# Spare PSUM banks for probability transposes, split layernorm scalings and a last store from another queue

## The edit

The transposes of the first pair put chunk 1 into bank 7, those of pairs 28 to 30 put chunk 1 into bank 0 (pair 30 also puts chunk 4 into bank 2), and those of the last pair go round three banks, not two. The waits of TensorE are changed to match. The layernorm scalings of two of the sequences are done two tiles to a step; the other two sequences keep four. ScalarE's queue stores the very last tile.

```diff
-    for at, phase, b, stages in ((2, 1, 1, (0, 2)), (5, 1, 3, (0, 2)),
-                                 (NP + 3, 2, 0, (0, 1, 2)), (3 * NP + 3, 2, 2, (0, 1, 2))):
-        for i, stage in enumerate(stages):
-            NORM_STEPS[at + i] = (norm_of(phase, b), b, stage)
+    ALL, LOW, HIGH = range(TB), range(TB // 2), range(TB // 2, TB)
+    for at, phase, b, stages in ((2, 1, 1, ((0, ALL), (2, ALL))),
+                                 (5, 1, 3, ((0, ALL), (2, LOW), (2, HIGH))),
+                                 (NP + 3, 2, 0, ((0, ALL), (1, LOW), (1, HIGH), (2, LOW), (2, HIGH))),
+                                 (3 * NP + 3, 2, 2, ((0, ALL), (1, ALL), (2, ALL)))):
+        for i, (stage, tiles) in enumerate(stages):
+            NORM_STEPS[at + i] = (norm_of(phase, b), b, stage, tiles)
...
-        T_BANK = [PT[0], PT[1], SCORE[2], SCORE[3], PT[0], PT[1]]
-        T_BANK_LAST = [PT[0], PT[1], PT[0], PT[1], PT[0], PT[1]]
+        def t_banks(g):
+            if g == 0:
+                return [PT[0], ZT, SCORE[2], SCORE[3], PT[0], PT[1]]
+            if g == G - 1:
+                return [PT[0], PT[1], MISC, PT[0], PT[1], MISC]
+            if g >= G - 4:
+                return [PT[0], MISC, SCORE[2], SCORE[3], SCORE[1] if g == G - 2 else PT[0], PT[1]]
+            return [PT[0], PT[1], SCORE[2], SCORE[3], PT[0], PT[1]]
...
-            for m in range(MB):
-                sp.wait_ge(resid_done, resids(1, E - 1) + m)
-                sp.dma_start(tile_of(out_dram, E - 1, m), tile_of(x_res, E - 1, m)).then_inc(out_done, 16)
+            sp.wait_ge(resid_done, resids(1, E - 1))
+            sp.dma_start(tile_of(out_dram, E - 1, 0), tile_of(x_res, E - 1, 0)).then_inc(out_done, 16)
...
             ffn(1)
+            act.wait_ge(resid_done, resids(1, E - 1) + 1)
+            act.dma_start(tile_of(out_dram, E - 1, 1), tile_of(x_res, E - 1, 1)).then_inc(out_done, 16)
...
                 if g >= 1:
                     pe.wait_ge(s_masked, g * CPP + CPP)
+                    if g == 1:
+                        pe.wait_ge(v_side_read, 1)
+                    if g == G - 3:
+                        pe.wait_ge(misc_free, G - 3)
                     transposes(*before(b, p, 1), 1)
...
-                    for k in (4, 5):
-                        pe.wait_ge(pt_evac[k % 2], (g - 1) * 3 + 1)
-                        transposes(*before(b, p, 1), k)
+                    if g < G - 1:
+                        pe.wait_ge(pt_evac[0], (g - 1) * 3 + 1)
+                    transposes(*before(b, p, 1), 4)
+                    if 1 < g < G - 3:
+                        pe.wait_ge(pt_evac[1], (g - 1) * 3 + 1)
+                    transposes(*before(b, p, 1), 5)
...
-            for k in range(2, 6):
-                pe.wait_ge(pt_evac[k % 2], (G - 1) * 3 + k // 2)
-                transposes(B - 1, NP - 1, k)
+            transposes(B - 1, NP - 1, 2)
+            pe.wait_ge(pt_evac[0], (G - 1) * 3 + 1)
+            transposes(B - 1, NP - 1, 3)
+            pe.wait_ge(pt_evac[1], (G - 1) * 3 + 1)
+            transposes(B - 1, NP - 1, 4)
+            pe.wait_ge(pt_evac[0], (G - 1) * 3 + 2)
+            transposes(B - 1, NP - 1, 5)
```

More of the change, by code:

```diff
@@ L658, in evac_pt @@
                 h, c = k // 3, k % 3
-                bank = (T_BANK if g < G - 1 else T_BANK_LAST)[k]
+                bank = t_banks(g)[k]
                 act.copy(probT[:, p % 2, h, PT_AT[c]:PT_AT[c] + PT_WIDTH[c]], bank[:, 0:PT_WIDTH[c]]).then_inc(pt_evac[1], 1)
@@ L724, in norm_stats, with norm_once, norm_twice @@
                                   ALU.mult, ALU.add).then_inc(var_ready, 1)
-            def norm_once(n, b):
+            def norm_once(n, b, tiles=ALL):
                 slot = n % NSLOT
                 dve.wait_ge(rstd_ready, scaled(n))
-                for t in range(TB):
+                for t in tiles:
                     dve.tensor_scalar(tile(x_norm, b, t), tile(x_res, b, t), mean_var[:, slot, t, 0:1],
                                       st_rstd[:, slot, t:t + 1], ALU.subtract, ALU.mult).then_inc(normed_once, 1)
-            def norm_twice(n, b):
+            def norm_twice(n, b, tiles=ALL):
                 slot = n % NSLOT
                 dve.wait_ge(rstd_ready, scaled(n))
-                for t in range(TB):
+                for t in tiles:
                     dve.tensor_scalar(tile(x_norm2, b, t), tile(x_res, b, t), mean_var[:, slot, t, 0:1],
@@ L999, in step @@
                 if norm:
-                    n, nb, stage = norm
+                    n, nb, stage, tiles = norm
                     if stage == 0:
@@ L1007, in step @@
                     if stage == 1:
-                        norm_once(n, nb)
+                        norm_once(n, nb, tiles)
                     if stage == 2:
-                        norm_twice(n, nb)
+                        norm_twice(n, nb, tiles)
                 if g >= 2:
```

## What the kernel has to compute

```python
x = x + 0.5 * ffn(layernorm(x), ...)
x = x + attn(layernorm(x), ...)
x = x + 0.5 * ffn(layernorm(x), ...)

# ffn: layernorm again, a dense layer added to x, then 8 experts on their own rows
x_attn = layernorm(x) @ attn_w + attn_b + x
g = x_attn.reshape(2, 8, 128, 128)
h = gelu(einsum('metd,edf->metf', g, w1) + b1)
y = einsum('metf,efd->metd', h, w2) + b2
out = gelu(y @ next_w + next_b)

# attn: layernorm again, 16 heads, causal softmax
q, k, v = x @ W_q + b_q, x @ W_k + b_k, x @ W_v + b_v
pattern = softmax(where(causal, q k^T / 8, -inf))
attn_out = einsum('bhqk,bkhe->bqhe', pattern, v) @ W_o + b_o
```

## Where the time went without the edit

| what | before |
|---|---|
| median of 3 runs | 408.14 us (407.9 to 408.49) |
| the profiled execution | 407.47 us, span 405.7 us |
| TensorE busy | 396.0 us (98%), granted clock 0.999 |
| VectorE busy | 303.2 us (75%) |
| ScalarE busy | 295.7 us (73%) |
| GpSimd busy | 265.2 us (65%) |
| chain that ended last | TensorE 83%, VectorE 7%, GpSimd 4%, ScalarE 3% |

### One profiled run, no edit

One profiled execution on the slowest core, in us unless ns is written; L12 is line 12 of the kernel. 1 busy time (PEld: TensorE's weight loads), 2 busy tenths in 40 slices (PEclk: granted clock), 3 DMA queues, 4 the chain that ended last, 5 costly groups with the idle time before them and its releaser, 6 DMA issues.

```text
span 405.7 us, 8306 instructions
## 1 busy us (share of the span) xinstructions
PE 396.0 (98%) x2831; PEld 305.2 (75%) x2831; DVE 303.2 (75%) x1027; ACT 295.7 (73%) x827; POOL 265.2 (65%) x352
## 2 busy tenths in 40 slices
PE   6999989999999999999999999999999999999997
PEld 6889877777777877667777777777777776679886
DVE  5879588989988479998784887888749998553332
ACT  3555799887788577888883889888758879833564
POOL 5365169998999848989874889888835866511000
PEclk9999999999999999999999999999999999999999
DMA  7992000000000000000000000000052000001521
GB/s 203 267 259 78 2 1 2 2 1 2 2 0 2 0 2 2 2 1 2 1 2 2 0 2 1 2 2 0 3 139 71 2 0 2 2 0 42 147 74 52
DMA packets 23171, 13.93 MB, mean 34 GB/s; under 512 B 7069, under 2 KB 20954, under 8 KB 23130
## 3 DMA queue, kind: packets, MB, share of 16 engines
q1 hardware_dynamic: 22976, 13.34, 12.4%
q10 hardware_dynamic: 154, 0.07, 0.1%
HBM read 12.35 MB, written 1.05 MB: 33 GB/s over the span
## 4 chain that ended last, share of the span: by engine, by line
PE 83%; DVE 7%; POOL 4%; ACT 3%; SPq 1%; DMA 1%; issue 0%; DVEq 0%; ACTq 0%
PE bank L1322 15%; PE bank L1306 14%; PE bank L1293 14%; PE bank L1150 7%; PE bank L1161 6%; PE bank L1063 6%; PE bank L1064 4%; PE bank L1065 4%; PE bank L1340 4%; DVE prob L945 2%; ACT prob L650 2%; POOL prob L463 2%; PE bank L1331 2%; PE bank L1177 2%; PE bank L1136 1%; PE bank L1083 1%
## 5 line engine op out<-in xcount | busy, mean ns | idle before, releaser
L463 POOL TENSOR_TENSOR prob<-prob,row_rec 128x384 f32<-128x384 f32 (+3 forms) x256 | 176.2, 721 | 58.6 <-DVE row_rec L952 58.4
L650 ACT ACTIVATE prob<-prob,neg_max 128x128 f32<-128x128 f32 (+3 forms) x256 | 140.2, 549 | 30.0 <-DVE neg_max L945 30.0
L945 DVE CUSTOM_DVE_ANT_0 prob<-bank,mask 128x128 f32<-128x128 f32 (+3 forms) x256 | 109.4, 483 | 26.4 <-PE bank L1293 25.7
L1306 PE MATMUL bank<-ident,prob 128*128 128x128 f32 x640 | 85.8, 273 | 1.3 <-ACT probT L660 0.7
L1306 PEld LDWEIGHTS bank<-ident,prob 128*128 128x128 f32 x640 | 74.9, 141 | 14.4 <-ACT probT L660 1.5
L1322 PE MATMUL bank<-probT,v_sb 128*64 128x256 f32 (+3 forms) x512 | 76.0, 439 | 0.0
L961 DVE COPY probT<-bank 128x512 f32<-128x512 f32 (+1 forms) x96 | 56.2, 596 | 23.1 <-PE bank L1306 20.9
L1322 PEld LDWEIGHTS bank<-probT,v_sb 128*64 128x64 f32 x512 | 33.9, 136 | 42.8 <-issue 38.2
L660 ACT COPY probT<-bank 128x512 f32<-128x512 f32 (+1 forms) x96 | 48.3, 510 | 13.6 <-PE bank L1306 11.5
L650 ACT ACTIVATION_READ_ACCUMULATOR prob<-prob,neg_max 128x1 f32 x256 | 47.8, 187 | 0.0
L1293 PE MATMUL bank<-k_hi,q_lo 64*128 64x128 f32 (+3 forms) x256 | 44.8, 345 | 1.0 <-DVE q_lo L875 1.0
(11 more groups left out here) (123 smaller groups left out, 643.4 us busy)
## 6 DMA issues: line engine op xcount, KB each, us to landing
w_sb<-in_L_ffn_w SPq DMA_DIRECT2D x32, 256.0 KB, 5.3
out_x<-x_res SPq DMA_DIRECT2D x7, 128.0 KB, 1.9
x_res<-in_L_attn_resid_stream SPq DMA_DIRECT2D x2, 256.0 KB, 5.1
probT<-in_L_attn_W_q SPq DMA_DIRECT2D x1, 512.0 KB, 6.9
probT<-in_L_attn_W_k SPq DMA_DIRECT2D x1, 512.0 KB, 8.8
probT<-in_L_attn_W_v SPq DMA_DIRECT2D x1, 512.0 KB, 7.7
wo<-in_L_attn_W_o SPq DMA_DIRECT2D x1, 512.0 KB, 7.1
bv_row<-in_L_attn_b_v SPq DMA_DIRECT2D x1, 512.0 KB, 8.0
```

Of the source, the lines that this page charges most:

```text
L463: pool.tensor_tensor(chunk, chunk, row_rec[:, p % 2, s:s + 1].broadcast_to([P, P * (qi + 1)]), ALU.mult).then_inc(prob_ready, 1)
L650: act.activation(chunk, chunk, ACT.Exp, bias=neg_max[:, p % 2, s:s + 1], scale=-1.0, accum_out=row_sum[:, p % 2, s:s + 1]).then_inc(exp_do ...
L945: dve.tensor_tensor_reduce(prob[:, p % 2, h, Q_AT[qi]:Q_AT[qi] + w], src, mask[:, S - w:S], -SCALE, BIG, ALU.add, ALU.min, neg_max[:, p % ...
L1306: ins = pe.transpose(bank[:, at + (qi - key) * P:at + (qi - key + 1) * P], prob[:, p % 2, h, Q_AT[qi] + key * P:Q_AT[qi] + (key + 1) * P], ...
```

## Expected

TensorE, busy 98% of the span, was taken to bound the kernel, so only gaps in its row could be won. Terms of -0.5, -0.7, -0.4 and -0.2 us sum to -1.8, taken as -1.6: 406.5 us, range 405.9 to 407.5.

## Timing with the edit

The kernel now needs 0.53% less time.

The kernel with the change takes 405.67 us (median of 6 runs, 405.2 to 406.49) against 408.14 us before (6 runs). The ratio is 0.9947 with a 95% interval of 0.9935 to 0.9959, so it is faster by 1.7 to 2.7 us. The profiled execution took 405.2 us, its span 403.4 us, before 407.47 and 405.7 us.

A forecast was written before the change was run, and what follows sets the result against it.

The forecast's parts named there:

- discount: Whole sum: some of the 1.8 us is given back to waits just behind, so 1.6 us is taken.
- Halved scalings: Steps 6 and 12: halving shortens TensorE's waits of 0.31 and 0.50 us for VectorE's query split; -0.7 us.
- a doubt whether step 6 would close quite: Step 6: its gap may not close quite, since the queries must still pass ScalarE.
- more than either gap: Steps 6 and 12: halving takes about 0.96 us off VectorE's chain, more than either gap of 0.31 and 0.50 us.
- Entry: Step 1: with bank 7, the last two transposes lose their 0.53 us wait for ScalarE's copy; -0.5 us.
- Exit: Steps 29 to 31 gain nothing; a third bank nearly ends the last pair's 0.32 and 0.18 us waits; -0.4 us.
- Last store: Kernel end: idle ScalarE issues the last store at once, not second behind SyncE's first; -0.2 us.

## Review

### Why the prediction was right in direction and too small

Forecast were 406.5 us, 1.6 us less than before, from 1.8 us of gaps less a discount. Measured were 405.67 us, 0.2 us under the lower end of the range that was given; by the ratio 0.9947 the kernel is 1.7 to 2.7 us faster. The main cause is the one forecast: TensorE is the engine that binds, and the change closes breaks in its row. No engine works faster; the busy times are the same, and between the two traces 2.21 us of waiting are gone, 1.02 us by the halved scalings, 0.95 to 0.96 us by the banks and 0.23 us by the last store. Each part put alone into the kernel before shows the same amount in its trace, to 0.01 us. The medians differ by 2.47 us; what lies beyond the 2.21 us is within the scatter of the runs.

What was too small is the price of the gaps. The forecast took the idle time shown in front of an instruction and shaved some terms, which made 1.8 us; the gaps that closed came to 0.76 + 1.02 + 0.48 + 0.23 = 2.49 us. The terms, one by one:

- **Halved scalings (VectorE's, ahead of the split of the queries that steps 6 and 12 end on), forecast 0.7 us, measured 1.02 us.** This is the term that was mis-sized most. With the halving put alone into the kernel before, it took 406.66 against 407.85 us, and steps 6 and 12 fell from 9.26 and 9.52 to 8.88 us, the length of the other steps with the same work (7, 11 and 13 to 16 among them). The forecast took the idle times in front of the first score matmul, 0.31 and 0.50 us, and a doubt whether step 6 would close quite. Counted from start to start of TensorE's own instructions the gaps were 0.38 and 0.64 us, and both closed to nothing.
- **That a gap caps the gain** was forecast ("more than either gap") and holds: with three scalings left in place and one moved, the relief was 0.58 us and not the 1.15 us of two moved (forecast 0.96), yet steps 6 and 12 lasted 8.88 and 8.94 us, so 0.96 of the 1.02 us were still won.
- **Entry, forecast 0.5 us, measured 0.48 us net, but by two errors that cancel: that is luck.** The wait for a bank cost 0.76 us and not 0.53, as the start times show; and step 2 gave back 0.28 us, of which this term had nothing. There the third pair of score chunks waits for ScalarE's copy of chunk 3, second in its queue. With that copy put first, step 2 lasted 8.91 us and not 9.18.
- **Exit, forecast 0.4 us, measured 0.48 us.** As forecast, the freer banks brought nothing for the pairs ahead of the last, where the split queries and ScalarE's copies come last. The third bank for the last pair brought all of it: from its last twelve transposes' first weight load to the dense layer's it is 1.31 us in place of 1.79. With the banks alone the kernel took 406.71 against 407.85 us.
- **Last store, forecast 0.2 us, measured 0.23 us in the traces.** ScalarE issues 0.03 us after the last residual, while SyncE had to end its first issue. The store moved alone took 407.93 against 407.85 us, with an interval of about 0.4 us each way, so no time shows this term; the tail behind the last matmul does, 3.18 to 3.19 against 3.42 to 3.43 us.
- **The discount of 0.2 us for waits just behind** was about right: one such wait came, the 0.28 us of step 2, and the forecast did not say where. The other steps gave back 0.04 us in all. From step 14 to step 30 all traces last 162.39 or 162.40 us, and from the last pair's dense layer to the last matmuls 46.27 us in each: what was won early arrives at the end in full.

The Trainium skill, in "Perfetto Trace Analysis", section "Optimization Strategy", advises to look for the gaps on the engine that binds and for the semaphore that ends each. The traces agree: five places in TensorE's row, -0.76, +0.28, -0.38, -0.64 and -0.48 us, and the store behind it, -0.23 us, make up 2.21 of the 2.27 us between the spans. The opening note of that page says that matmul busy time is a bad metric of how close a kernel is to its limit, because matmuls are pipelined. No run here tests that; what the runs do show is that the idle time between such matmuls misleads too, for it came out 0.07 to 0.23 us below what the gap cost.

The Trainium skill says in "Trainium Kernel Development and Optimization", section "Key Constraints", that issuing DMAs from several engines saves only the issue time of the sequencer. The traces agree: from the residual's end to the end of the issue 0.70 us became 0.41 us, and the store's landing took 1.6 us from ScalarE's queue and 1.7 us from SyncE's.

### What to carry to other kernels

Where TensorE is saturated, price a gap by the distance between two instruction starts on that engine, against the same pair in a step that has no gap; the idle column leaves part of it out. Then look one wait further: ask which copy, in which engine's queue, the next instruction but one needs, since a freed wait may only move there. Moving work off a chain pays until the gap is closed and not beyond, so move the least that covers it.

### What the runs showed of the hardware that was not expected

A step of TensorE that was left alone repeats to 0.02 us from trace to trace, but for one step in one trace that is 0.04 us longer (13 of the 32 steps last 8.87 or 8.88 us in all seven traces), while the time up to step 0 varies from 50.52 to 51.37 us. So a term of 0.3 us is read from two traces by stretches, where ten timed runs leave it open.

The four scalings behind GpSimd's power did not take equal times. By the start of the next instruction, two took 0.70 us, three 1.27 or 1.28 us and four 1.85 us, so the third and the fourth cost 0.57 to 0.58 us each and the first two 0.35. The traces show what goes with it: GpSimd runs four operations beside them, which scale rows of the probabilities and start within 0.1 us of the four. By line, in step 6 before (durations in ns least/median/most, first and last start):

```profile
L739 DVE TENSOR_SCALAR x_norm<-x_res,mean_var,st_rstd x4: 422/542/650, 106.1 to 107.4; 128x128 f32<-128x128 f32 x4
...
L463 POOL TENSOR_TENSOR prob<-prob,row_rec x4: 399/506/613, 106.1 to 107.4; 128x128 f32<-128x128 f32 x2, 128x256 f32<-128x256 f32 x2
```

The scalings are all of one size, and each lasts about as long as the operation of GpSimd beside it, 0.42 to 0.44 us beside the two small ones and 0.65 us beside the two large ones. In step 13 before, GpSimd is done at 176.46 us, as the second of the four scalings ends; the first two lasted 0.67 and 0.65 us and the last two 0.34 us each. So halving takes off the two scalings that stood beside GpSimd's large operations, which is why the relief was 1.15 us and not half of the chain. No run changed what GpSimd does at that time, so that the one slows the other is not shown.
